# Half-array score products, two heads issued alternately, and stacked keys without a zero copy

## The chip, the cores and the metric

The kernel runs on all 8 cores of one Trainium2 chip. Every core computes 2 of the 16 sequences, with no exchange between cores. The metric is the device time of the slowest core, in microseconds (us).

## What is computed

The input x is 16 x 256 x 256, a second input ctx has the same shape. One layer of cross-attention and one of experts, cut to what matters:

```python
def mha(xq, xk, xv, Wq, bq, Wk, bk, Wv, bv, Wo, bo, causal):    # H = 16 heads of HD = 16
    q = einsum('bsd,hde->bhse', xq, Wq) + bq
    k = einsum('bsd,hde->bhse', xk, Wk) + bk
    v = einsum('bsd,hde->bhse', xv, Wv) + bv
    scores = einsum('bhqe,bhke->bhqk', q, k) / sqrt(HD)          # masked if causal
    out = einsum('bhqk,bhke->bhqe', softmax(scores), v)
    return concat_heads(out) @ Wo + bo

h   = mha(n, n, n, ..., causal=True)          # n = layernorm(x)
x   = x + mha(h, ctx, ctx, ..., causal=False)
y   = layernorm(x)
w   = top-2 of (y @ W_gate + b_gate), by value
x   = x + sum over 8 experts of w_e * (relu(y @ W1_e + b1_e) @ W2_e + b2_e)
```

## The kernel before

Each core has two images (q = 0, 1) and goes through four units u: the causal attention of image 0 and 1, then the second attention of image 0 and 1. Each unit has 16 heads; m counts halves of 8 heads. The order of all engines comes from one list of ticks written out by hand: `S_AT` says in which tick the scores of head g are made, `T_AT` in which the shifted scores of head n, `VALUES_AT` when four heads are multiplied with the values, `JOBS_AT` when projections and transposes (the jobs `q1`, `k1`, `v1`, `k2`, `mt`, `hd`, `ot` and so on) run. Every engine walks the same ticks in program order and waits on semaphores.

Queries and keys are split into a high and a low part in a 32-bit type and stacked, so that one product gives the sum of the partial products. The stack takes BLOCKS = 4 partitions an element, 64 partitions (ROWS) a head. `stack_q[q]` is [128, 8, 256]: an even head lies in partitions 0 to 63, the odd head of the pair in 64 to 127 of the same slot `at(h)`. `stack_k[q]` is [128, 8, 2, 256]: copy c holds the keys in the 64 partitions of parity c, and zeros in the other 64. A product over all 128 rows with copy h % 2 therefore picks one head. The fourth row of each block is -1 in the keys; once the row maxima are known, they are written into the matching rows of `stack_q` (`maxima`, a DMA of ScalarE's queue), and the same product gives the scores less the maximum.

What follows whom:
- GpSimd (`set_minus`, L411 to L417) fills `stack_k`: four times zeros over 128 partitions (L413) and four times -1 over 64 (L415), two of each an image. It also makes the reciprocal roots of the layer norms (`root`, L405) and later a causal mask on each exponential.
- SyncE's `fill_keys` (L338 to L346) sends six DMAs of 128 KB a unit from the staging buffer (which lies in the weights of the last two experts, `w_down`) to `stack_k`; `fill_queries` (L348 to L362) sends the queries. ScalarE may split the weights of expert 6 (`weight_high`, L488) only once the keys of the last unit have been moved.
- TensorE, in each tick: `scores` (L967, two 128x128 by 128x256 products into `s_bank`), then `shifted` (L980, two into `t_bank`), then values (L1001, 16 products of 32 output columns, four side by side in the array), then the jobs (L804, L812, L922 and others). `scores(g)` waits for the row maximum of head g - 2, `shifted(n)` for the exponential of head n - 2.
- VectorE takes the row maxima (L639 and L642 in the causal units, L635 in the others), ScalarE the exponentials (L499). Both read PSUM.
- In the first stage VectorE normalises x (`ln_normalise`, L623) for image 0, and again for image 1; TensorE transposes the result (L819) and projects it (L812, L804).

Of the kernel before, what the change touches and what calls it, by code (L numbers as in the profile page):

```python
# [55 lines left out]
OFFSET = BLOCKS - 1  # L56
KEY_DMAS = 2 * OFFSET
DMA_INC = 16
# [21 lines left out]
S_AT = {start + i: 8 * m + i for m, start in enumerate(S_START) for i in range(HALF)}  # L80
T_AT = {start + i: 8 * m + i for m, start in enumerate(T_START) for i in range(HALF)}


# [87 lines left out]
def build(nc, x, ctxT, watt, w12, wg, bcol, brow, b2, const, out):  # L171
    ctx = ExitStack()
    with ctx:
# [24 lines left out]

        stack_k = [sb(f"stack_k{q}", [P, HALF, 2, S], F32R) for q in range(B)]
        val = [sb(f"val{q}", [P, 2, H, 2 * HD], F32) for q in range(B)]  # L200
# [37 lines left out]
        def bank(name):  # L238
# [19 lines left out]
            sem(n) for n in ("w_hi", "w_lo", "w_lo_pool", "wg_split", "b2_split"))  # L258
        blocks_set, zero_set = sem("blocks_set"), sem("zero_set")
        minus_set = [sem(f"minus_set{q}") for q in range(B)]  # L260
# [48 lines left out]
        def _(sp):  # L309
# [21 lines left out]
            def fill_keys(u):  # L331

                q = u % B
                sp.wait_ge(minus_set[q], 2)
                if u >= B:
                    sp.wait_ge(st_done, H * (q + 1))

                name = "k1" if u < B else "k2"  # L338
                for r in range(OFFSET):
                    if r == 0:  # L340
                        sp.wait_ge(high[name], 2 * (q + 1))
                    elif r == K_LOW:
                        sp.wait_ge(read[name], 2 * (q + 1))
                    for c in range(2):
                        sp.dma_start(stack_k[q][ROWS * c + r:ROWS * (c + 1):BLOCKS, :, c, :].bitcast(F32),  # L345
                                     staging_k[ROWS * c:ROWS * (c + 1), r].bitcast(F32)).then_inc(filled_k, DMA_INC)  # L346

# [54 lines left out]
        def _(pool):  # L402
# [7 lines left out]

            def set_minus(q, c):  # L411

                nc.gpsimd.memset(stack_k[q][:, :, c, :].bitcast(F32), 0.0).then_inc(zero_set, 1)  # L413
                pool.wait_ge(zero_set, 2 * q + c + 1)
                nc.gpsimd.memset(stack_k[q][ROWS * c:ROWS * (c + 1), :, c, :].bitcast(F32), -1.0) \  # L415
                    .then_inc(minus_set[q], 1)
                pool.wait_ge(minus_set[q], c + 1)  # L417

# [19 lines left out]

            set_blocks()
            set_minus(0, 0)  # L440
            pool.wait_ge(const_in, 2 * DMA_INC)
            root(ln1, 0)
            set_minus(0, 1)
            root(ln1, 1)
            nc.gpsimd.memset(val[0][:], 1.0).then_inc(val_set[0], 1)
            nc.gpsimd.memset(val[1][:], 1.0).then_inc(val_set[1], 1)
            set_minus(1, 0)
            set_minus(1, 1)
            for tick in TICKS:
# [16 lines left out]
                if T_AT.get(tick, H * UNITS) < H * B:  # L466

                    n = T_AT[tick]
                    pool.wait_ge(exp_done, n + 1)
                    diagonal = prob[:, n % HALF, P:3 * P].rearrange("p (b q) -> p b q", b=2)  # L470
                    nc.gpsimd.affine_select(out=diagonal, in_=diagonal, compare_op=ALU.is_ge, fill=0.0, base=0,  # L471
                                            pattern=[[0, 2], [1, P]], channel_multiplier=-1).then_inc(masked, 1)
# [7 lines left out]
        def _(act):  # L480
# [9 lines left out]
            def exponent(n):  # L490
                m, h = n // 8, n % H
                act.wait_ge(st_done, n + 1)
                if n >= HALF and n % 4 == 0:
                    act.wait_ge(av_done, n // 4 - 1)
                elif n == 0:
                    act.wait_ge(ctx_split, B)
                    act.wait_ge(done["foldb"], 1)
                low = P if m // 2 < B else 0
                nc.scalar.activation(prob[:, h % HALF, low:], t_bank[n % 2][:, low:], ACT.Exp, scale=HD ** -0.5) \  # L499
                    .then_inc(exp_done, 1)  # L500
# [290 lines left out]
        def _(pe):  # L791
# [173 lines left out]
            def scores(g, c):  # L965
                h, q = g % H, g // H % B
                return nc.tensor.matmul(s_bank[g % 2][:, c * S:(c + 1) * S], stack_q[q][:, at(h), c * P:(c + 1) * P],  # L967
                                        stack_k[q][:, at(h), h % 2, :], start=True, stop=True)

# [7 lines left out]
            def shifted(n, c):  # L977
                h, u = n % H, n // H
                col = S * (1 - c if u < B else c)
                return nc.tensor.matmul(t_bank[n % 2][:, col:col + S],  # L980
                                        stack_k[u % B][:, at(h), h % 2, c * P:(c + 1) * P],
                                        stack_q[u % B][:, at(h), :], start=True, stop=True)

# [21 lines left out]
            for tick in TICKS:  # L1005
                g, n = S_AT.get(tick), T_AT.get(tick)
                if g is not None:
                    scores_wait(g)
                    scores(g, 0)
                    scores(g, 1).then_inc(s_done, 1)  # L1010
                if n is not None:
                    shifted_wait(n)
                    shifted(n, 0)
                    shifted(n, 1).then_inc(st_done, 1)
# [57 lines left out]
```

## Time and profile before

| | |
|---|---|
| Time, median of 3 runs | 175.15 us (174.99 to 176.21) |
| Profiled execution, slowest core | span 172.7 us (cores: 168.4 to 172.7) |
| TensorE busy | 150.5 us (87%), 1200 products |
| Weight loads | 130.4 us (76%) |
| VectorE | 108.4 us (63%) |
| ScalarE | 92.5 us (54%) |
| GpSimd | 75.0 us (43%) |
| Scores L967 | 128 products, 30.5 us |
| Shifted scores L980 | 128 products, 26.1 us |

The profile lists no time of its own for the profiled execution beyond its span; 2.45 us lie between that span and the median of the runs. TensorE's busy time is modelled from pipelined products, so a busy TensorE is not one at its peak. An average over the span mixes stages: up to about 36 us the inputs are prepared, up to about 121 us attention runs, and the rest is the experts. The granted TensorE clock is given as a share of full speed.

### The profile page before, as it was taken

To read this page: it belongs to the slowest core of one execution; us is meant where nothing else is said; L and a number is where in the kernel's file an instruction comes from. 1 tells how busy PE (TensorE), PEld (TensorE's weight loads), DVE (VectorE), ACT (ScalarE), POOL (GpSimd) and SP (SyncE) were. 2 spreads that over 40 slices of the span, in tenths; PEclk is the share of its full clock that TensorE was granted. 3 is DMA by queue.
4 is the path that set the end of the run, shared out by engine and by line. 5 is a ranking of instruction groups with operands and counts; after the bars stand their busy time and mean duration, and the time that the engine had idled before them with its cause. 6 is when DMAs were issued, how large, how long until landed. Compare 5 with 4: busy or idle time off the path is not lost.

```text
span 172.7 us, 3379 instructions; the slowest of 8 cores (168.4 to 172.7 us)
## 1 busy us (share of the span) xinstructions
PE 150.5 (87%) x1200; PEld 130.4 (76%) x1200; DVE 108.4 (63%) x323; ACT 92.5 (54%) x184; POOL 75.0 (43%) x89
## 2 busy tenths in 40 slices
PE   6426978838989899999699999999999999999991
PEld 5216977726976777886486868688999999999991
DVE  0396655559798995689658977620675754753343
ACT  2024126172578688974197868679463445544530
POOL 8463990239489888471220000103523423463320
PEclk9955559995699999999999999999999999999999
DMA  4899324898632545378618000000000000010001
GB/s 90 222 263 274 123 88 72 202 270 186 191 121 85 167 127 185 78 176 260 164 31 192 23 6 0 6 2 0 4 0 0 4 2 0 15 49 0 0 0 61
DMA packets 15707, 16.13 MB, mean 93 GB/s; under 512 B 1515, under 2 KB 14539, under 8 KB 15691
## 3 DMA queue, kind: packets, MB, share of 16 engines
q1 hardware_dynamic: 15611, 15.86, 35.0%
q8 instruction: 9, 0.15, 0.4%
q10 hardware_dynamic: 80, 0.07, 0.1%
q14 instruction: 7, 0.06, 0.1%
HBM read 7.98 MB, written 0.52 MB: 49 GB/s over the span
## 4 chain that ended last, share of the span: by engine, by line
PE 68%; DVE 11%; DMA 9%; SPq 4%; ACT 3%; issue 2%; POOL 0%; ACTq 0%; DVEq 0%; POOLq 0%
PE g_bank L804 20%; PE s_bank L804 10%; PE t_bank L980 8%; PE s_bank L967 8%; PE g_bank L812 7%; PE o_bank L1001 7%; DVE res L623 4%; DMA stack_q<-staging_q 3%; DMA cst<-in_const 3%; DMA stack_k<-w_down 3%; SPq L345 2%; PE g_bank L922 2%; SPq L361 1%; ACT prob L499 1%; DVE s_bank L642 1%
## 5 line engine op out<-in xcount | busy, mean ns | idle before, releaser
L499 ACT ACTIVATE prob<-t_bank 128x384 f32<-128x384 f32 (+1 forms) x64 | 32.8, 544 | 9.7 <-PE t_bank L980 7.6
L967 PE MATMUL s_bank<-stack_k,stack_q 128*128 128x256 f32 x128 | 30.5, 326 | 7.0 <-DVE mx L642 4.5
L967 PEld LDWEIGHTS s_bank<-stack_k,stack_q 128*128 128x128 f32 x128 | 20.4, 201 | 13.5 <-issue 9.0
L980 PE MATMUL t_bank<-stack_q,stack_k 128*128 128x256 f32 x128 | 26.1, 294 | 1.5 <-DMA stack_q<-mrow 1.2
L476 POOL TENSOR_TENSOR staging_q<-raw_own,staging_q 128x512 fp32r<-128x512 f32 x10 | 12.9, 1294 | 22.6 <-ACT staging_q L560 22.5
L980 PEld LDWEIGHTS t_bank<-stack_q,stack_k 128*128 128x128 f32 x128 | 19.4, 191 | 3.8 <-ACT prob L499 1.8
L635 DVE TENSOR_REDUCE mx<-s_bank 128x2 f32<-128x512 f32 x32 | 20.7, 686 | 2.0 <-PE s_bank L967 1.5
L804 PE MATMUL g_bank<-act_t,w_up 128*128 128x256 f32 x132 | 17.5, 283 | 0.0
L804 PEld LDWEIGHTS g_bank<-act_t,w_up 128*128 128x128 f32 x132 | 16.3, 188 | 0.7 <-issue 0.4
L812 PE MATMUL g_bank<-act_t,w_att 128*128 128x256 f32 x72 | 14.0, 354 | 2.5 <-DVE act_t L664 1.5
L405 POOL TENSOR_TENSOR rstd<-rstd,cst 128x2 f32<-128x2 f32 x4 | 3.1, 773 | 29.6 <-DVE rstd L618 27.2
L1001 PE MATMUL o_bank<-prob,val 128*32 128x256 f32 (+1 forms) x256 | 15.4, 358 | 0.0
L471 POOL TENSOR_SCALAR_AFFINE_SELECT prob<-prob 128x256 f32<-128x256 f32 x32 | 13.8, 449 | 3.5 <-ACT prob L499 3.2
L812 PEld LDWEIGHTS g_bank<-act_t,w_att 128*128 128x128 f32 x72 | 12.7, 258 | 3.3 <-issue 1.9
L642 DVE CUSTOM_DVE_ANT_0 s_bank<-s_bank,cst 128x256 f32<-128x256 f32 x32 | 14.9, 465 | 0.0
L725 DVE SCALAR_TENSOR_TENSOR sums<-g_bank,wexp,sums 128x256 f32<-128x256 f32 x20 | 8.8, 479 | 8.1 <-PE g_bank L804 7.9
L639 DVE CUSTOM_DVE_ANT_0 s_bank<-s_bank,cst 128x128 f32<-128x128 f32 x32 | 9.7, 303 | 3.8 <-PE s_bank L967 3.3
L577 ACT ACTIVATE staging_q<-g_bank,bias 128x512 fp32r<-128x512 f32 x8 | 5.4, 693 | 11.8 <-PE g_bank L812 6.8
L804 PE MATMUL g_bank<-w_down,staging_q 128*128 128x256 f32 x84 | 11.2, 282 | 0.0
L476 POOL TENSOR_TENSOR o_t<-x_in,o_t 128x512 fp32r<-128x512 f32 x5 | 6.5, 1290 | 10.2 <-ACT o_t L560 10.2
L1001 PEld LDWEIGHTS o_bank<-prob,val 128*32 128x32 f32 x256 | 6.7, 109 | 4.9
L804 PEld LDWEIGHTS g_bank<-w_down,staging_q 128*128 128x128 f32 x84 | 10.4, 188 | 0.0
(146 smaller groups left out, 288.4 us busy)
## 6 DMA issues: line engine op xcount, KB each, us to landing
stack_k<-w_down SPq DMA_DIRECT2D x24, 128.0 KB, 3.4
stack_q<-staging_q SPq DMA_DIRECT2D x8, 256.0 KB, 4.7
sums<-in_w SPq DMA_DIRECT2D x4, 512.0 KB, 5.1
raw_own<-in_w SPq DMA_DIRECT2D x4, 512.0 KB, 4.6
stack_q<-staging_q SPq DMA_DIRECT2D x16, 128.0 KB, 2.7
prob<-in_watt SPq DMA_DIRECT2D x3, 512.0 KB, 8.7
x_in<-in_x SPq DMA_DIRECT2D x2, 256.0 KB, 5.4
prob<-in_ctxT SPq DMA_DIRECT2D x1, 512.0 KB, 11.0
```

Source lines behind the costliest of these rows:

```text
L471: nc.gpsimd.affine_select(out=diagonal, in_=diagonal, compare_op=ALU.is_ge, fill=0.0, base=0, pattern=[[0, 2], [1, P]], channel_multiplier ...
L476: nc.gpsimd.tensor_tensor(hid[number % HIDDEN][:, LO], relu[number % HIDDEN][:], hid[number % HIDDEN][:, HI], ALU.subtract).then_inc(hid_l ...
L499: nc.scalar.activation(prob[:, h % HALF, low:], t_bank[n % 2][:, low:], ACT.Exp, scale=HD ** -0.5) \
L635: nc.vector.tensor_reduce(mx[q][:, :, col:col + 1], s[:, :].rearrange("p (c k) -> p c k", c=2), AX.X, ALU.max).then_inc(max_done, 1)
L639: nc.vector.tensor_tensor_reduce(out=s[:, 0:P], in0=s[:, 0:P], in1=cst[:, CAUSAL + P:CAUSAL + 2 * P], scale=1.0, scalar=-3e38, op0=ALU.add ...
L642: nc.vector.tensor_tensor_reduce(out=s[:, S:2 * S], in0=s[:, S:2 * S], in1=cst[:, CAUSAL:CAUSAL + 2 * P], scale=1.0, scalar=-3e38, op0=ALU ...
L725: ins = nc.vector.scalar_tensor_tensor(out=acc[q][:, t, :], in0=g[:, t, :], scalar=wexp[q][:, t, number % E:number % E + 1], in1=before_su ...
L804: last = nc.tensor.matmul(g[:, o * D:(o + 1) * D], still[:, a, c, o * P:(o + 1) * P], moving[:, b, c, :], start=(c == 0 and a == b), stop= ...
L812: last = nc.tensor.matmul(g[:, 0:S], weights[:, a, c, o * P:(o + 1) * P], data[:, b, c, :], start=(c == 0 and a == b), stop=(c == C2 - 1 a ...
L967: return nc.tensor.matmul(s_bank[g % 2][:, c * S:(c + 1) * S], stack_q[q][:, at(h), c * P:(c + 1) * P], stack_k[q][:, at(h), h % 2, :], st ...
L980: return nc.tensor.matmul(t_bank[n % 2][:, col:col + S], stack_k[u % B][:, at(h), h % 2, c * P:(c + 1) * P], stack_q[u % B][:, at(h), :], ...
L1001: last = nc.tensor.matmul(o_bank[32 * i:32 * i + 32, lo:base + S], val[q][:, c, h, :], src, start=(c == 0), stop=(c == 1), skip_group_chec ...
```

## The change

`stack_k` loses its second copy: both heads of a pair lie in one slot, as in `stack_q`, and the products take only the 64 partitions of their head. GpSimd fills an image's keys with one memset of -1 over 128 partitions and 2048 elements. SyncE moves the keys of both parities in one DMA of 32 partitions, so three a unit. In a tick with both kinds of scores TensorE issues them alternately, and both waits stand ahead of all four products. The shifted heads of three of the eight halves are taken with odd and even swapped, so that the two heads of such a tick always lie in different halves of the array; the mask and the exponential follow that order.

```diff
-KEY_DMAS = 2 * OFFSET
+KEY_DMAS = OFFSET
+T_ODD_FIRST = {0, 3, 6}
+def t_head(n):
+    return (n ^ 1 if n // 8 in T_ODD_FIRST else n) % H
+def row_half(h):
+    return slice(ROWS * (h % 2), ROWS * (h % 2 + 1))
...
-        stack_k = [sb(f"stack_k{q}", [P, HALF, 2, S], F32R) for q in range(B)]
+        stack_k = [sb(f"stack_k{q}", [P, HALF, S], F32R) for q in range(B)]
...
-                    for c in range(2):
-                        sp.dma_start(stack_k[q][ROWS * c + r:ROWS * (c + 1):BLOCKS, :, c, :].bitcast(F32),
-                                     staging_k[ROWS * c:ROWS * (c + 1), r].bitcast(F32)).then_inc(filled_k, DMA_INC)
+                    sp.dma_start(stack_k[q][r:P:BLOCKS, :, :].bitcast(F32),
+                                 staging_k[:, r].bitcast(F32)).then_inc(filled_k, DMA_INC)
...
-            def set_minus(q, c):
-                nc.gpsimd.memset(stack_k[q][:, :, c, :].bitcast(F32), 0.0).then_inc(zero_set, 1)
-                pool.wait_ge(zero_set, 2 * q + c + 1)
-                nc.gpsimd.memset(stack_k[q][ROWS * c:ROWS * (c + 1), :, c, :].bitcast(F32), -1.0) \
-                    .then_inc(minus_set[q], 1)
-                pool.wait_ge(minus_set[q], c + 1)
+            def set_minus(q):
+                nc.gpsimd.memset(stack_k[q][:].bitcast(F32), -1.0).then_inc(minus_set[q], 1)
...
-            set_minus(0, 0)
+            set_minus(0)
             pool.wait_ge(const_in, 2 * DMA_INC)
             root(ln1, 0)
-            set_minus(0, 1)
             root(ln1, 1)
             nc.gpsimd.memset(val[0][:], 1.0).then_inc(val_set[0], 1)
             nc.gpsimd.memset(val[1][:], 1.0).then_inc(val_set[1], 1)
-            set_minus(1, 0)
-            set_minus(1, 1)
+            set_minus(1)
...
             def scores(g, c):
                 h, q = g % H, g // H % B
-                return nc.tensor.matmul(s_bank[g % 2][:, c * S:(c + 1) * S], stack_q[q][:, at(h), c * P:(c + 1) * P],
-                                        stack_k[q][:, at(h), h % 2, :], start=True, stop=True)
+                rows64 = row_half(h)
+                return nc.tensor.matmul(s_bank[g % 2][:, c * S:(c + 1) * S],
+                                        stack_q[q][rows64, at(h), c * P:(c + 1) * P],
+                                        stack_k[q][rows64, at(h), :], start=True, stop=True)
...
                     scores_wait(g)
+                if n is not None:
+                    shifted_wait(n)
+                if g is not None and n is not None:
+                    scores(g, 0)
+                    shifted(n, 0)
+                    scores(g, 1).then_inc(s_done, 1)
+                    shifted(n, 1).then_inc(st_done, 1)
+                elif g is not None:
                     scores(g, 0)
                     scores(g, 1).then_inc(s_done, 1)
-                if n is not None:
-                    shifted_wait(n)
+                elif n is not None:
                     shifted(n, 0)
                     shifted(n, 1).then_inc(st_done, 1)
```

`shifted` changes as `scores` does, with h = t_head(n).

## Rows read from the trace of the kernel before

**Rows 1.** The page's first line

```profile
span 172.7 us, 3379 instructions; the slowest of 8 cores (168.4 to 172.7 us)
```

**Rows 2.** Windows: length, busy us (count) of PE, PEld, DVE, ACT, POOL, clock, DMA share, GB/s

```profile
50.00:60.00 10.00, 9.01 (x82) 6.96 (x81) 9.34 (x47) 7.15 (x18) 8.92 (x15) 1.00 0.48 144
90.00:100.00 10.00, 9.73 (x90) 7.66 (x88) 8.53 (x17) 8.09 (x16) 0.00 (x0) 1.00 0.45 105
```

**Rows 3.** Timelines, 74 to 90 us, of ScalarE and SyncE's queue: start, length, what [idle before]

```profile
86.25 0.63 ACT L488 ACTIVATE w_down<-sums 128x512 fp32r<-128x512 f32 x1 [2.98 <-DMA stack_k<-w_down]
...
77.46 4.38 SPq L345 DMA_DIRECT2D stack_k<-w_down  x6
```

**Rows 4.** One line, L623: ns min/median/max

```profile
L623 DVE TENSOR_SCALAR res<-x_in,mv,rstd x4: 1317/1914/1970, 8.0 to 20.3; 128x256 f32<-128x256 f32 x4
L623 DVE TENSOR_SCALAR x_in<-res,mv,rstd x4: 406/410/412, 111.4 to 137.9; 128x256 f32<-128x256 f32 x4
```

**Rows 5.** Timeline of VectorE, 4 to 30 us

```profile
8.04 3.75 DVE L623 TENSOR_SCALAR res<-x_in,mv,rstd 128x256 f32<-128x256 f32 x2 [2.87 <-POOL rstd L405]
...
19.05 3.21 DVE L623 TENSOR_SCALAR res<-x_in,mv,rstd 128x256 f32<-128x256 f32 x2
```

**Rows 6.** Timeline of GpSimd, 0 to 48 us

```profile
7.95 1.81 POOL L413 MEMSET stack_k<- 128x2048 f32 x1
9.81 1.83 POOL L415 MEMSET stack_k<- 64x2048 f32 x1
...
24.05 1.80 POOL L415 MEMSET stack_k<- 64x2048 f32 x1
```

**Rows 7.** Timelines of ScalarE and VectorE, 4 to 46 us

```profile
9.76 1.15 ACT L488 ACTIVATE w_att<-prob 128x512 fp32r<-128x512 f32 x2 [7.67 <-DMA prob<-in_watt]
13.06 0.60 ACT L525 ACTIVATE act_t<-g_bank 128x512 fp32r<-128x512 f32 x1 [2.16 <-PE g_bank L819]
...
13.69 0.69 DVE L664 TENSOR_TENSOR act_t<-g_bank,act_t 128x512 fp32r<-128x512 f32 x1 [0.71 <-ACT act_t L525]
```

**Rows 8.** Timeline of TensorE, 12 to 24 us

```profile
22.70 1.65 PE L812 MATMUL g_bank<-act_t,w_att 128*128 128x256 f32 x6 [0.99 <-DVE w_down L732]
```

**Rows 9.** Chain of waits in order of time: start, length, what

```profile
29.57 5.97 DMA stack_q<-staging_q
...
42.55 1.28 PE g_bank L812 x6
```

**Rows 10.** Windows of 2 us on core 0

```profile
26.00:28.00 2.00, 2.00 (x12) 1.70 (x11) 1.18 (x2) 0.94 (x2) 0.00 (x0) 0.98 0.00 0
36.00:38.00 2.00, 0.45 (x2) 0.30 (x2) 1.64 (x7) 2.00 (x5) 0.49 (x1) 1.00 1.10 256
42.00:44.00 2.00, 2.00 (x11) 2.00 (x11) 1.68 (x7) 0.50 (x2) 1.70 (x6) 0.50 0.85 261
```

**Rows 11.** Chain of waits, TensorE's steps in steady stretches and at borders

```profile
102.78 0.43 PE s_bank L967 x2
...
121.84 0.54 PE g_bank L905 x4
122.37 3.02 PE s_bank L804 x24
125.39 2.83 PE g_bank L804 x24
128.23 0.44 PE g_bank L922 x4
```

**Rows 12.** Groups by line and form: busy us, mean ns, idle before

```profile
L967 PEld LDWEIGHTS s_bank<-stack_k,stack_q 128*128 128x128 f32 x128 | 20.4, 201 | 13.5 <-issue 9.0 <-DVE mx L642 3.3 <-DVE mx L635 0.5
...
L1001 PE MATMUL o_bank<-prob,val 128*32 128x256 f32 x192 | 13.7, 387 | 0.0
```

**Rows 13.** One line, L980: what its engine idled for before it

```profile
  ACT prob L499: 2.0, 6
```

**Rows 14.** DMA issues: KB each, median us to landing

```profile
stack_q<-staging_q SPq DMA_DIRECT2D x8, 256.0 KB, 4.7
```

More of the change, by code:

```diff
@@ L258, in build @@
             sem(n) for n in ("w_hi", "w_lo", "w_lo_pool", "wg_split", "b2_split"))
-        blocks_set, zero_set = sem("blocks_set"), sem("zero_set")
+        blocks_set = sem("blocks_set")
         minus_set = [sem(f"minus_set{q}") for q in range(B)]
@@ L333, in fill_keys @@
                 q = u % B
-                sp.wait_ge(minus_set[q], 2)
+                sp.wait_ge(minus_set[q], 1)
                 if u >= B:
@@ L469, in _ @@
                     pool.wait_ge(exp_done, n + 1)
-                    diagonal = prob[:, n % HALF, P:3 * P].rearrange("p (b q) -> p b q", b=2)
+                    diagonal = prob[:, t_head(n) % HALF, P:3 * P].rearrange("p (b q) -> p b q", b=2)
                     nc.gpsimd.affine_select(out=diagonal, in_=diagonal, compare_op=ALU.is_ge, fill=0.0, base=0,
@@ L490, in exponent @@
             def exponent(n):
-                m, h = n // 8, n % H
+                m, h = n // 8, t_head(n)
                 act.wait_ge(st_done, n + 1)
@@ L977, in shifted @@
             def shifted(n, c):
-                h, u = n % H, n // H
+                h, u = t_head(n), n // H
+                rows64 = row_half(h)
                 col = S * (1 - c if u < B else c)
                 return nc.tensor.matmul(t_bank[n % 2][:, col:col + S],
-                                        stack_k[u % B][:, at(h), h % 2, c * P:(c + 1) * P],
-                                        stack_q[u % B][:, at(h), :], start=True, stop=True)
+                                        stack_k[u % B][rows64, at(h), c * P:(c + 1) * P],
+                                        stack_q[u % B][rows64, at(h), :], start=True, stop=True)
             def values(group):
```

## Prediction

> **What bounds the kernel now.** I read the page's head first, then the windows by stage, the chain of waits, the groups by line and last the timelines of single engines. The profiled execution spans 172.7 us [rows 1]; the median of the runs is 175.15 us, so 2.45 us lie around the span, and I sum changes against the span and add them to the median.
>
> The chain of waits falls into four stretches. Up to 36 us it runs through two VectorE normalisations, the first projections and the DMA that stacks the queries. From 36 to 57 us VectorE's row maxima set the pace: in 50 to 60 us it is busy 9.34 of 10 us [rows 2]. From 57 to 121 us the chain is nearly all TensorE, but VectorE has little room beside it (8.53 of 10 us in 90 to 100 us [rows 2]), and there is one hole where ScalarE waits 2.98 us for the key DMAs [rows 3]. From 121 us to the end it is the experts' products, which the change leaves alone.
>
> So the change can pay in three places: ahead of 36 us, in TensorE's work from 57 to 121 us as far as VectorE follows, and in the hole.
>
> **Part 1: GpSimd's fills, eight down to two.** The reader should see that the memsets on GpSimd hold VectorE up. The same normalisation (L623, 128x256) takes 1.3 to 1.97 us in the first stage and 0.41 us later [rows 4]. The first pair starts at 8.04 and takes 3.75 us, just as two fills run from 7.95 to 11.64; the second pair takes 3.21 us from 19.05, under the fills that go on to 25.85 [rows 5, 6].
> The SBUF page of the Trainium skill ("SBUF — State Buffer", Who interferes with whom) says a two-port VectorE operation and a GpSimd operation exclude each other for a whole instruction; the trace agrees (3.75 against 0.82 us).
>
> First pair: the fill set_minus(0, 1) is gone, so it takes 2 x 0.41 = 0.82 us and ends at 8.86, 2.93 us sooner. Next late are the weights: ScalarE's two copies run 9.76 to 10.91 us, and it must do them before it evacuates the transposes. Then come that 0.60 us copy and VectorE's 0.69 us subtraction, which ended at 14.38 before [rows 7]: 10.91 + 0.60 + 0.69 is 12.2, with waits between the engines 12.35. Gain 2.04 us, bounded by 0 and the full 2.93.
> Second pair: the one fill of image 1 follows the reciprocal root and two memsets, all 2.04 us earlier, and ends near 18.2 instead of 25.8. The pair, due at 17.0, is done near 19.0, ahead of TensorE's v1 block, which then ends at 21.70 - 2.04 = 19.66. TensorE's wait of 0.99 us before q1 [rows 8] goes. Together **-3.05**. The bounds are 0 (if the query DMA, 5.97 us to landing [rows 9], waits for traffic that does not move) and -3.9 (0.99 more than the full 2.93). The DMA engines move nothing from 26 to 28 us [rows 10], so I take the shift whole.
>
> **Part 2: four half-array products instead of four full ones.** In a steady stretch two 128x256 products take 0.24 us, 0.118 each (24 take 2.83) [rows 11]. Row halves side by side are not in this trace; column quarters are: 192 products of 387 ns each make 13.7 us of busy time [rows 12], so they run beside each other, loads too. If row halves do likewise, a tick with both scores and shifted scores costs two steps, not four: it saves 0.236 us. There are 43 such ticks, 10.1 us of TensorE. Between two ticks with shifted scores alone one more step (0.118) overlaps. The lower bound is no overlap, saving 0. I take full overlap, by the nearest row.
> The price is the change of array shape. Behind the column-tiled values the next pair takes 0.43 us where 0.24 (two steps of 0.118) is normal: +0.19. The four 8-row products L905 take 0.54 against 0.44 for four full-height transposes, and the 24 products behind them 3.02 against 2.83, so +0.10 and +0.19 [rows 11]. The old scores pay nothing against projections and transposes; the new ones pay at each such border. I take 0.20 a border (bounds 0 and 0.25).
> "TensorEngine Tiling (Array Packing)", Key Properties, in the Trainium skill, says that changing the tiling mode drains the engine while tiles of one mode work independently; the trace agrees as far as [rows 11] show it, 0.10 to 0.19 us a border, and by those numbers the sum below stands. The page "TensorE: Matmul & The Clock Gate" (Part 3) gives 3.07x for four row tiles; an estimate at that efficiency would save 0.165, not 0.236, a tick, and make the sum below +0.5 instead of -1.35 (175.7 us). No row here shows it.
>
> By ticks, counting from the schedule:
> - Ticks 9 to 12, at the lower clock (0.50 [rows 10]) and TensorE-bound (k2 takes 1.28 us for 6 products, 0.213 each [rows 9]): no overlap, 5 exposed borders. Loads are slower there too, so 0.3 each: **+1.5**.
> - Ticks 13 to 24: VectorE-bound, nothing gained. The scores now stand behind the wait for the exponential too; L980 waited 2.0 us for it in 6 places [rows 13]. Queued behind it are scores, and VectorE waits for those. Bounds 0 and 2.0; I take **+0.5**.
> - Ticks 25 to 42: 8 x 0.236 and 3 x 0.118 saved, 12 borders paid: -1.89 - 0.35 + 2.4 = **+0.2**.
> - Ticks 43 to 57: VectorE-bound, then the hole. SyncE issues three key DMAs instead of six (4.38 us for six [rows 3]), so the last is out 2.2 us sooner; bytes are the same, and 256 KB land in 4.7 us [rows 14]. Bounds 0 and -2.2; I take **-0.7**.
> - Ticks 58 to 62: 3 x 0.236 saved, 6 borders, partly in the hole: **+0.3**.
> - Ticks 63 to 78: 15 x 0.236 - 9 x 0.20 = -1.74 of TensorE, but VectorE idles only 1.47 of 10 us there [rows 2], partly for copies it must wait for: **-0.9**.
> - Ticks 79 to 91: 7 borders less 5 x 0.118: **+0.8**.
>
> Sum: -3.05 + 1.5 + 0.5 + 0.2 - 0.7 + 0.3 - 0.9 + 0.8 = -1.35. Span 171.35, median **173.8 us**. The other fills that go (1.8 us each on GpSimd [rows 6]) have no listener: they end at 25.85 us and are followed by an idle GpSimd; if something waited, each would be worth its 1.8.
>
> **Rivals.**
> (a) The borders cost nothing when only the row count halves. Then ticks 9 to 12 give 0, 25 to 42 -2.2, 58 to 62 -0.5, 63 to 78 -1.5 (VectorE faster by its waits, too), 79 to 91 -0.6: -3.05 + 0.5 - 2.2 - 0.7 - 0.5 - 1.5 - 0.6 = -8.05, **167.1 us**. For it: nothing in the trace shows this very shape, and the column count stays. Against it: the 8-row products pay on both sides [rows 11].
> (b) The halves do not overlap (for instance because weights load one after another: a load of 128 columns lasts 201 ns on average [rows 12], longer than the step of 118), while borders still cost. The sum loses 2.24 (ticks 25 to 42), 0.7 (58 to 62), 2.7 (63 to 78: +1.8 in place of -0.9) and 0.6 (79 to 91): -1.35 + 6.24 = +4.9, **180.0 us**, slower. It takes effect by shares: the sum is -1.35 + 6.24 x the share of the overlap lost, so the sign turns once less than 0.185 of the 0.236 us a tick is gained, and the kernel is slower by over 1% below 0.12.
> (c) The granted clock falls once more. Before, it was 1.00 in 36 to 38 us, where TensorE was busy 0.45 of 2 us, and 0.50 in 42 to 44 [rows 10], that is 2.4 and 1.2 GHz. Halving the scores in the VectorE-bound ticks 13 to 24 makes TensorE sparse there. At 0.213 instead of 0.118 us a product, 3.4 to 6.8 us at the low clock lose 1.5 to 3: about **176.0 us**.
> (d) The early gain is swallowed by the query DMA: 173.8 + 3.05 = **176.9 us**. Against it the idle DMA engines at 26 us.
>
> **How the numbers follow.** Forecast 0.42, (a) 0.13, (b) 0.13, (c) 0.24, (d) 0.08. A measurement tells about 1% here, 1.75 us. The forecast's own range is 172 to 175.5, so half of it is faster by over 1%; with (a) and a few cases of cheap borders in (c), faster 0.36. Half of the forecast and most of (c) are within: 0.37. (b), the worse end of (c) and of (d): slower 0.27. The range goes from 169.0 (borders at half their price, VectorE keeping up) to 179.5, which leaves out most of (a) and half of (b).
>
> **What would show it.** Right: L623 at 0.4 us in the first pair; q1 starting near 19.7 us; scores and shifted products starting within some 20 ns of each other, a both-tick at 0.24 us; the first pair after a projection 0.2 us late; the key wait under 2.98 us. Wrong: products still 118 ns apart (b), projections right behind scores with no gap (a), a clock of 0.5 between 46 and 60 us (c), the query DMA landing still at 35.5 us (d).

## The result, and the profile after

The changed kernel takes 179.87 us (median of 4 runs, 177.20 to 181.24) against 175.07 us for the kernel before (174.59 to 176.21) on the same chip. The ratio is 1.0172, with a 95% interval of 1.0088 to 1.0255: slower, by about 1 to 2.5%, where 173.8 us was forecast. All ratios in this document leave out slow runs, which are over 1.5% above the fastest of their kernel or have one die at a lower granted clock (two of the four here), so this one is smaller than the 1.027 of the medians. The profiled execution was the fastest of the four, 177.20 us.

The page of the changed kernel:

```profile
span 175.5 us, 3379 instructions; the slowest of 8 cores (171.6 to 175.5 us)
...
PE 155.2 (88%) x1200; PEld 124.5 (71%) x1200; DVE 102.6 (58%) x323; ACT 92.8 (53%) x184; POOL 64.4 (37%) x83
...
PEclk9965799975555599999659999999999999999999
...
L973 PE MATMUL s_bank<-stack_k,stack_q 64*128 64x256 f32 x128 | 33.2, 375 | 8.3 <-DVE mx L647 4.8
...
L988 PE MATMUL t_bank<-stack_q,stack_k 64*128 64x256 f32 x128 | 30.9, 370 | 0.0
```

VectorE is 5.8 us less busy and GpSimd 10.6 us, yet the span is 2.8 us longer than [rows 1]. What stands out is the line of the granted clock: from the tenth slice (a slice is 4.4 us) it reads 5 for five slices in a row, where the attention starts. The windows of the slowest core, 7, with the columns of [rows 2]:

```profile
36.00:38.00 2.00, 1.51 (x7) 0.70 (x6) 1.85 (x13) 0.00 (x0) 2.00 (x3) 0.81 0.98 158
...
42.00:44.00 2.00, 1.98 (x10) 1.46 (x9) 0.78 (x5) 1.14 (x2) 0.00 (x0) 0.50 0.28 98
...
48.00:52.00 4.00, 3.51 (x25) 2.26 (x28) 3.15 (x19) 3.26 (x8) 3.11 (x6) 0.50 0.10 36
...
50.00:60.00 10.00, 9.43 (x68) 5.88 (x68) 6.55 (x37) 6.23 (x15) 7.49 (x12) 0.50 0.35 109
...
87.00:91.00 4.00, 4.00 (x18) 3.06 (x17) 2.28 (x4) 2.80 (x6) 1.13 (x1) 0.50 0.26 53
...
90.00:100.00 10.00, 9.16 (x84) 6.23 (x84) 6.39 (x12) 6.93 (x13) 0.00 (x0) 0.91 0.46 104
```

In 50 to 60 us the clock was 1.00 and VectorE, busy for 9.34 us, set the pace [rows 2]. Now it is 0.50 (1.2 GHz), 68 products run instead of 82, and VectorE is busy for 6.55 us. The waits of that window, before and after (VectorE's step on the left waits for TensorE's product; us in total, times, longest):

```profile
DVE s_bank L639 <- PE s_bank L967: 0.5, 1, 0.5
...
DVE s_bank L644 <- PE s_bank L973: 3.5, 4, 1.4
```

VectorE waits 3.5 us for the scores instead of 0.5, so TensorE is the bound there. The clock does the same on all 8 cores. It stays at 0.50 from 34 to 37 us until 58 to 61 us (on core 3 from 30.3 us, with a break of 3.5 us), on core 7 from 37.2 to 61.1, where before it came back at 42 to 46.5 us. Four cores fall once more, for 3 to 7 us, between 83 and 92 us; before, two did.

To see where the time went I took, in each kernel's trace, the start of the first product of a head's scores, S0, S8 and so on, of the last shifted product (T63) and the end, each as the mean of the 8 cores:

| us | S0 | S8 | S12 | S25 | S32 | S45 | S48 | S63 | T63 | end |
|---|---|---|---|---|---|---|---|---|---|---|
| before | 29.8 | 39.6 | 44.1 | 56.1 | 71.7 | 81.9 | 90.0 | 102.9 | 115.1 | 171.0 |
| after | 26.9 | 37.1 | 43.2 | 58.0 | 73.8 | 84.3 | 92.3 | 104.8 | 117.4 | 173.5 |
| difference | -2.8 | -2.6 | -0.9 | +1.9 | +2.2 | +2.4 | +2.3 | +1.9 | +2.3 | +2.5 |

S8 opens tick 9, S12 tick 13, S25 tick 26, S32 tick 43, S45 tick 58, S48 tick 63 and S63 tick 78; T63 is in tick 91. The early gain of 2.8 us is there. It is lost between S8 and S25, first 1.6 us and then 2.8 us. The stretch from S12 to S25 holds tick 25 too: by ticks, 13 to 24 lose 2.4 us and 25 to 42 lose 0.7 us.

The start of the changed kernel, core 7. Timelines of VectorE, GpSimd and TensorE (start, length, what):

```profile
7.85 0.73 DVE L628 TENSOR_SCALAR res<-x_in,mv,rstd 128x256 f32<-128x256 f32 x2 [2.50 <-POOL rstd L416]
...
17.55 1.34 DVE L628 TENSOR_SCALAR res<-x_in,mv,rstd 128x256 f32<-128x256 f32 x2
```

```profile
7.12 0.69 POOL L416 TENSOR_TENSOR rstd<-rstd,cst 128x2 f32<-128x2 f32 x1 [4.05 <-DMA cst<-in_const]
...
16.63 1.80 POOL L424 MEMSET stack_k<- 128x2048 f32 x1
```

```profile
20.00 1.67 PE L817 MATMUL g_bank<-act_t,w_att 128*128 128x256 f32 x12
```

The first pair takes 0.73 us instead of 3.75 [rows 5], with no fill beside it; the second 1.34 instead of 3.21, beside the tail of the one fill left. `q1` starts at 20.00, not 22.70 [rows 8].

The chain of waits of the same core:

```profile
25.63 6.23 DMA stack_q<-staging_q
...
38.23 0.72 PE s_bank L973 x2
38.95 1.58 PE g_bank L817 x6
...
103.58 0.43 PE s_bank L973 x2
```

The query DMA lands at 25.63 + 6.23 = 31.86 us, 3.7 us sooner than before (29.57 + 5.97 [rows 9]). At 38.95 six `k2` products behind a pair of scores take 1.58 us, against 1.28 [rows 9], both at the low clock: that is the border, 0.30. The pair ahead of them takes 0.72 where two steps of 0.213 are 0.43.

TensorE's timeline, at the low clock and then at the full one:

```profile
57.96 0.58 PE L973 MATMUL s_bank<-stack_k,stack_q 64*128 64x256 f32 x1
57.97 0.58 PE L988 MATMUL t_bank<-stack_q,stack_k 64*128 64x256 f32 x1
...
63.75 0.38 PE L973 MATMUL s_bank<-stack_k,stack_q 64*128 64x256 f32 x1
63.75 0.38 PE L988 MATMUL t_bank<-stack_q,stack_k 64*128 64x256 f32 x1
63.97 0.28 PE L973 MATMUL s_bank<-stack_k,stack_q 64*128 64x256 f32 x1
63.97 0.47 PE L988 MATMUL t_bank<-stack_q,stack_k 64*128 64x256 f32 x2
64.09 0.47 PE L973 MATMUL s_bank<-stack_k,stack_q 64*128 64x256 f32 x2
```

A product of `s_bank` and one of `t_bank` start within 10 ns of each other. The second couple is 0.22 us behind the first, 0.10 of it paid for the border, and the third 0.12. So the overlap that was forecast is whole, loads included.

The hole before the last unit, timelines of ScalarE and of SyncE's queue:

```profile
86.15 0.63 ACT L493 ACTIVATE w_down<-sums 128x512 fp32r<-128x512 f32 x1 [1.88 <-DMA stack_k<-w_down]
```

```profile
78.00 1.90 SPq L356 DMA_DIRECT2D stack_k<-w_down  x3
```

Three key DMAs are issued in 1.90 us instead of six in 4.38, and ScalarE waits 1.88 instead of 2.98 us [rows 3]. The stretch from S32 to S45 is 0.2 us longer all the same.

### The profile page after: what moved, and what is told of

Read it like the earlier page. It is cut to its first block, busy times and chain, and to the rows that moved or that the text cites. A ratio compares the mean times of both kernels' runs of the same rounds, so it can differ in the third digit from the quotient of the medians.

```text
span 175.5 us, 3379 instructions; the slowest of 8 cores (171.6 to 175.5 us)
## 1 busy us (share of the span) xinstructions
PE 155.2 (88%) x1200; PEld 124.5 (71%) x1200; DVE 102.6 (58%) x323; ACT 92.8 (53%) x184; POOL 64.4 (37%) x83
## 4 chain that ended last, share of the span: by engine, by line
PE 69%; DVE 13%; DMA 8%; issue 3%; SPq 2%; ACT 2%; POOL 1%; DVEq 0%; ACTq 0%
PE g_bank L809 22%; PE s_bank L973 12%; PE s_bank L809 10%; PE g_bank L817 8%; PE o_bank L1009 7%; DMA prob<-in_watt 4%; DVE mx L640 4%; DMA stack_q<-staging_q 4%; PE t_bank L988 3%; PE g_bank L927 2%; DVE s_bank L647 1%; SPq L372 1%; DVE s_bank L644 1%; PE g_bank L952 1%; ACT staging_q L582 1%
## 5 line engine op out<-in xcount | busy, mean ns | idle before, releaser
L973 PE MATMUL s_bank<-stack_k,stack_q 64*128 64x256 f32 x128 | 33.2, 375 | 8.3 <-DVE mx L647 4.8
L973 PEld LDWEIGHTS s_bank<-stack_k,stack_q 64*128 64x128 f32 x128 | 22.0, 228 | 20.2 <-issue 13.1
L988 PE MATMUL t_bank<-stack_q,stack_k 64*128 64x256 f32 x128 | 30.9, 370 | 0.0
L988 PEld LDWEIGHTS t_bank<-stack_q,stack_k 64*128 64x128 f32 x128 | 20.5, 222 | 2.9 <-issue 1.5
L481 POOL TENSOR_TENSOR staging_q<-raw_own,staging_q 128x512 fp32r<-128x512 f32 x10 | 12.9, 1291 | 23.1 <-ACT staging_q L565 23.0
L1009 PE MATMUL o_bank<-prob,val 128*32 128x256 f32 (+1 forms) x256 | 16.7, 383 | 0.0
L817 PE MATMUL g_bank<-act_t,w_att 128*128 128x256 f32 x72 | 13.5, 341 | 3.4 <-DVE act_t L669 3.4
L647 DVE CUSTOM_DVE_ANT_0 s_bank<-s_bank,cst 128x256 f32<-128x256 f32 x32 | 14.9, 467 | 0.0
L817 PEld LDWEIGHTS g_bank<-act_t,w_att 128*128 128x128 f32 x72 | 11.7, 237 | 4.5 <-DVE w_att L611 3.6
L560 ACT ACTIVATE raw_own<-g_bank,bias 128x256 f32<-128x256 f32 x14 | 5.9, 471 | 8.6 <-PE g_bank L809 8.6
```

Source lines behind the costliest of these rows:

```text
L481: nc.gpsimd.tensor_tensor(hid[number % HIDDEN][:, LO], relu[number % HIDDEN][:], hid[number % HIDDEN][:, HI], ALU.subtract).then_inc(hid_l ...
L647: nc.vector.tensor_tensor_reduce(out=s[:, S:2 * S], in0=s[:, S:2 * S], in1=cst[:, CAUSAL:CAUSAL + 2 * P], scale=1.0, scalar=-3e38, op0=ALU ...
L817: last = nc.tensor.matmul(g[:, 0:S], weights[:, a, c, o * P:(o + 1) * P], data[:, b, c, :], start=(c == 0 and a == b), stop=(c == C2 - 1 a ...
L988: return nc.tensor.matmul(t_bank[n % 2][:, col:col + S], stack_k[u % B][rows64, at(h), c * P:(c + 1) * P], stack_q[u % B][rows64, at(h), : ...
L1009: last = nc.tensor.matmul(o_bank[32 * i:32 * i + 32, lo:base + S], val[q][:, c, h, :], src, start=(c == 0), stop=(c == 1), skip_group_chec ...
```

## The experiments

The working theory was that part 1 gains, borders lose as forecast, and the unforeseen loss is the clock, which falls because the half-array products leave the array less at work (near to rival (c), which blamed a TensorE with less to do). Against it stood: halves that don't overlap (rival (b)), the new order of issue and its waits, and the drained time at the borders as what pulls the clock down. All ratios are to the kernel before on the same chip. The last table has all runs together.

**1. The fills alone (e1_fills).** The kernel before, with the fills held back until VectorE is done:

```diff
+            pool.wait_ge(ln1, LN_STEPS)
             set_minus(0, 1)
...
+            pool.wait_ge(ln1, 2 * LN_STEPS)
             set_minus(1, 0)
```

> The kernel before, whole products and zero copies kept, but GpSimd's later fills of the key stacks wait until VectorE's normalisation of the image is done: part 1 of the prediction alone. If the fills hold VectorE up, the first two normalisations take 0.8 us each pair instead of 3.75 and 3.21, TensorE reaches q1 near 20 us instead of 22.7, and the time falls by 3.0 to 3.7 us, to 171.5 to 172.2 us. Rival: the earlier start moves the low-clock stretch (39.7 to 46.5 us before) and lengthens it, as in the changed kernel (37 to 61 us); then about 175 us or more.

174.00 us (10 runs) against 175.83, ratio 0.9937 (0.9891 to 0.9984). Repeated on another chip:

> e1 once more, on one chip with e8's kernel, to tell the two apart. If the moved fills are all of the gain: same as the chosen one, both 1.5 to 2 us below before.

173.99 us (6 runs) against 176.25, ratio 0.9877 (0.9818 to 0.9937). That is less than the 3.0 to 3.7 us expected. In the profiled executions (e1_fills against before) S0 comes 2.5 us sooner, but S8 only 1.9 and S12 to S45 1.8; another 1.0 comes between S45 and S48, from a cause that stays open, so that the end is 2.8 us sooner. So some 1.8 us of the early start reach the attention's later stages. The clock of its slowest core, core 1:

```profile
44.00:48.00 4.00, 3.31 (x20) 2.69 (x19) 3.35 (x19) 2.69 (x6) 2.07 (x4) 0.90 0.24 85
48.00:52.00 4.00, 3.91 (x36) 2.98 (x36) 3.89 (x23) 3.40 (x9) 3.53 (x6) 1.00 0.46 133
52.00:56.00 4.00, 3.07 (x37) 2.19 (x30) 3.52 (x14) 2.97 (x6) 4.00 (x8) 1.00 0.41 127
```

So the earlier start doesn't pull the clock down by itself.

**2. The order alone (e4_order).** Products over all 128 rows and the fills as before, but alternate issue, both waits ahead, and heads swapped.

```diff
+                if n is not None:
+                    shifted_wait(n)
+                if g is not None and n is not None:
+                    scores(g, 0)
+                    shifted(n, 0)
+                    scores(g, 1).then_inc(s_done, 1)
+                    shifted(n, 1).then_inc(st_done, 1)
```

> The kernel before with whole products, but issued alternately, both waits ahead and the odd-even swap, as in the changed kernel. If the order of waits is harmless: within 0.5 us of before, 175 us. If VectorE has to wait for scores that now stand behind the exponential (my +0.5 us, bound 2.0): 175.5 to 177 us, with more VectorE idle time before the row maxima.

176.81 us (10 runs) against 175.83, 1.0038 (0.9993 to 1.0082). S12 to S25 takes 12.1 us against 12.0 before. The wait for the exponential, now ahead of the scores, costs next to nothing there. Later it does cost: S48 to S63 takes 13.6 us instead of 12.9.

**3. Halves that can't overlap (e2_same_half).** The changed kernel, with the swap put so that both heads of a tick lie in the same half:

```diff
-T_ODD_FIRST = {0, 3, 6}
+T_ODD_FIRST = {1, 2, 4, 5, 7}
```

> The changed kernel with the odd-even swap inverted, so that both heads of a tick always lie in the same half of the array: half-array products, alternate issue and borders stay, the overlap goes. TensorE then streams as long as before the change, with half the rows at work. Theory that the clock follows how long TensorE streams: the clock is back at 1.00 soon after 47 us and the mean clock is 0.92 or more; time about 180 us by the lost overlap. Rival, that it follows how much of the array works: the clock stays low to 60 us or beyond, mean clock 0.88 or less, and 183 us or more.

186.76 us (4 runs) against 175.83, 1.0625 (1.0456 to 1.0795). TensorE's timeline on core 7:

```profile
80.00 0.28 PE L988 MATMUL t_bank<-stack_q,stack_k 64*128 64x256 f32 x1
80.12 0.28 PE L973 MATMUL s_bank<-stack_k,stack_q 64*128 64x256 f32 x1
...
80.28 0.28 PE L973 MATMUL s_bank<-stack_k,stack_q 64*128 64x256 f32 x1
80.40 0.28 PE L988 MATMUL t_bank<-stack_q,stack_k 64*128 64x256 f32 x1
```

Products in one half start 0.12 us apart, so the overlap in the changed kernel comes from the two halves. With it gone the loss against the kernel before is 6.3% instead of 1.7%, which refutes (b). TensorE now issues as many products one behind the other as before, and yet on seven cores the clock stays at 0.50 until 63 to 66.5 us (core 3: 53.6), and on all it dips again later (means of 0.853 to 0.908 by core). This is what was expected if the clock follows how much of the array works; a shorter streaming time alone is not what lowers it.

**4. Twice the pairs (e3_twice).** In the ticks below 25 with both kinds of scores (eleven; the expectation counts twelve), the four products are issued twice:

```diff
                 if g is not None and n is not None:
+                    if tick < 25:
+                        scores(g, 0)
+                        shifted(n, 0)
+                        scores(g, 1)
+                        shifted(n, 1)
                     scores(g, 0)
```

> The changed kernel, but in the ticks before 25 with both kinds of scores the four products are issued twice (the same results are written again). It adds 12 times 0.236 us of TensorE work in a stretch that VectorE bounds. Theory that a thinned-out TensorE keeps the clock low: clock back at 1.00 near 47 us, time 174 to 176 us. Rival, that the low clock comes from the borders or from the half-array products as such: the low stretch still lasts to 58 us or more, and the time is 180 to 182 us.

179.06 us (4 runs), 1.0161 (1.0029 to 1.0293). Windows of core 5:

```profile
44.00:48.00 4.00, 4.00 (x29) 3.43 (x28) 2.45 (x14) 2.19 (x4) 1.69 (x3) 0.50 0.05 16
48.00:52.00 4.00, 3.74 (x38) 2.80 (x36) 2.94 (x19) 2.63 (x6) 2.77 (x5) 0.79 0.39 131
52.00:56.00 4.00, 3.31 (x47) 2.63 (x49) 3.26 (x19) 3.59 (x8) 3.62 (x6) 1.00 0.18 34
```

More products bring the clock back at 48 to 52 us on all cores, some 10 us sooner than in the changed kernel. S12 to S25 takes 13.6 us instead of 14.8, and S8 to S12 is as long as in the changed kernel. The time lies between the two expectations (174 to 176, or 180 to 182 us): the clock comes back, but the time hardly moves.

**5. Where the halves are used.** Three kernels with stack_k's two copies, the fills as in experiment 1, and the changed order; only the ticks in which the products take 64 rows differ. The others take 128. Here is e5's; e6 has `12 < tick < 25` in its place and e7 `tick <= 12`:

```diff
+def rows_of(h, tick):
+    return slice(ROWS * (h % 2), ROWS * (h % 2 + 1)) if tick >= 25 else slice(0, P)
```

> Zero copies kept, GpSimd's fills moved as in e1, alternate issue; whole products up to tick 24, half-array products from tick 25 on. Theory that half-array work in the thin stretch up to tick 24 is what holds the clock down: clock back at 1.00 by 40 to 47 us, and from then on only my terms for ticks 25 to 91 count: 174 (e1) + 0.6 (order) + 0.4 by the borders, about 175 us. Rival, that half-array products lower the clock wherever they stand: a second low stretch near 83 to 92 us on most cores and 177 us or more.

> As e5, but half-array products in ticks 13 to 24 alone (12 overlapped pairs), whole ones elsewhere. It tells apart the thin pairs and the borders of ticks 9 to 12. If the pairs keep the array too idle: the clock comes back near 42 us, as in e1, and falls again between 46 and 60 us; time 176 to 178 us. If the borders ahead are to blame: clock as in e1, about 174.5 us.

> As e5, but half-array products in ticks 0 to 12 alone, where single scores alternate with projections: no overlap at all, only borders and half an array at work. If borders and half products there keep the clock from rising: low from about 35 us to 50 us or more, and 176 to 177.5 us, of which 1.5 us are the borders themselves. If the pairs of ticks 13 to 24 are to blame: the clock is back by 47 us and the time is near 175.5 us.

| | us, ratio | clock low until | S8 to S12 | S12 to S25 |
|---|---|---|---|---|
| e5, halves from 25 | 176.65, 1.0102 (0.9993 to 1.0211) | 38 to 42.5 | 4.9 | 12.0 |
| e6, halves in 13 to 24 | 176.26, 1.0045 (1.0002 to 1.0088) | up at 39 to 45, low again from 43 to 50 until 55 to 62 | 4.9 | 13.6 |
| e7, halves in 0 to 12 | 176.04, 1.0042 (0.9997 to 1.0087) | 45 to 52 | 6.4 | 12.7 |
| changed kernel, everywhere | 179.87, 1.0172 (1.0088 to 1.0255) | 58 to 61 | 6.2 | 14.8 |

Halves in ticks 0 to 12 pay the borders between S8 and S12 (+1.5 over e5) and hold the clock down for some 7 us more (47.5 against 40.7 us, means of the cores). Halves in ticks 13 to 24 bring it down again after it had risen. Only with both is it low right through. e6 came out as its first theory had it. e7's clock comes back between its two cases (50 us or more, or by 47), and its time is at the lower end of the first. e5 has the second low stretch of its rival, and a time just under the rival's 177 us. The clock also fell once more with halves in the later ticks; the windows of e5, core 0, whose clock was 1.00 up to 83.4 us:

```profile
83.00:87.00 4.00, 3.67 (x15) 3.03 (x16) 2.28 (x4) 2.88 (x7) 1.04 (x1) 0.56 0.28 54
87.00:91.00 4.00, 4.00 (x31) 2.97 (x29) 1.24 (x3) 1.25 (x3) 0.00 (x0) 0.59 0.68 151
```

Seven of its eight cores show this stretch, against none in e1_fills, one in e10_fills_again (the same kernel), one in e4_order and two in the kernel before, and S45 to S48 takes 9.2 us, where e1_fills takes 7.2. It begins at the hole before the last unit (on core 0 TensorE was busy 0.85 of the 1.4 us ahead of it), and no run tells whether the half products or their borders make it more frequent there.

**6. Halves without overlap or borders without halves (e9_same_13_24, e12_borders_13_24).** Two things in ticks 13 to 24 could still be what lowers the clock: that a product covers half the rows, or the drained time at the borders. e9 is e6 with the swap of experiment 3, so that its products run one behind the other like whole ones. e12 has whole products everywhere, and one short product of 64 rows by 64 columns ahead of each tick's scores, which pays the borders:

```diff
+                if g is not None and 12 < tick < 25:
+                    nc.tensor.matmul(s_bank[g % 2][:, 0:64], stack_q[q][row_half(g), at_h, 0:P],
+                                     stack_k[q][row_half(g), at_h, g % 2, 0:64], start=True, stop=True)
```

> As e6 (half-array products in ticks 13 to 24 alone, fills moved), but with the swap inverted, so that they do not overlap: TensorE streams as long as with whole products, with few borders, and only the share of the array differs from e1. If the clock follows that share: low between 46 and 60 us again, and 176 us or more. If it follows the streaming time, and e2 fell by its borders: clock at 1.00 from 44 us on, and 174 to 174.7 us.

> The kernel before with the fills moved, products over all 128 rows everywhere, alternate issue, and in ticks 13 to 24 one more product ahead of each tick's scores: 64 rows, 64 columns, overwritten by the scores. So each tick pays the two changes of array shape of the half products, and nearly all of its streaming is still over 128 rows. Compared by the stretch from head 12 to head 25 of the scores, mean of the cores: whole products 12.1 us (e5_full_early), half products without overlap 14.9 us (e9_same_13_24). Theory A (the clock falls because 64-row products leave the array less at work): the clock rises at 38 to 45 us and stays up, as in the whole-product kernels, and the stretch takes 12.1 us plus at most 12 ticks x 0.25 of borders and the extra product as far as VectorE does not cover them, 12.1 to 13.5; time 174.5 to 176. Theory B (it falls because of the drained time at the borders): the clock falls again at 43 to 50 us on most cores and the stretch takes 14 us or more; time 177 or more.

e9: 180.29 us (4 runs) against 176.25. e12: 177.96 us (4 runs) against 176.75; there is no ratio with an interval for either, so these two are read by their traces. Windows of e9, core 5:

```profile
44.00:48.00 4.00, 3.59 (x18) 2.57 (x18) 3.34 (x20) 2.56 (x7) 3.69 (x6) 0.73 0.23 67
48.00:52.00 4.00, 3.52 (x24) 2.65 (x26) 2.58 (x17) 2.73 (x7) 2.61 (x5) 0.50 0.22 77
52.00:56.00 4.00, 3.34 (x32) 2.24 (x28) 2.54 (x15) 1.71 (x5) 2.87 (x5) 0.50 0.45 133
```

Windows of e12, core 6, the slowest of its cores:

```profile
44.00:48.00 4.00, 4.00 (x21) 3.20 (x19) 3.07 (x16) 2.29 (x5) 2.07 (x3) 0.81 0.39 124
48.00:52.00 4.00, 3.95 (x24) 3.06 (x23) 3.11 (x19) 2.94 (x7) 2.75 (x5) 1.00 0.50 133
52.00:56.00 4.00, 4.00 (x35) 2.97 (x34) 2.94 (x15) 2.58 (x7) 3.72 (x6) 1.00 0.32 89
```

On all 8 cores of e9 the clock rises at 40 to 45 us and falls again at 43 to 49; S12 to S25 takes 14.9 us. On all 8 cores of e12 it comes back at 38 to 45.5 us and stays at 1.00 from there to beyond 60; the stretch takes 13.2 us. That is 1.1 over whole products (12.0 in e5): the price of the borders and the short products where VectorE covers most of it, at full clock. By stretch and clock this is theory A; the median of 177.96 us is above its 176, and its two fastest runs (176.81 and 176.88) lie between the ranges of the two theories.

The stretch in which e9's slowest core lost the clock, at 45.8 us, can be laid beside the same ticks of e5, where the products are whole. First e9, core 5, then e5, core 2:

```profile
42.80:45.80 3.00, 2.54 (x16) 1.93 (x16) 2.64 (x17) 2.25 (x5) 1.69 (x3) 1.00 0.39 128
...
42.50:45.50 3.00, 2.50 (x16) 2.04 (x16) 2.90 (x18) 2.28 (x6) 2.24 (x4) 1.00 0.07 22
```

Both start 16 products in 3 us and are busy for 2.5 us. In e5 the clock then stays at 1.00 up to 82.8 us. So neither TensorE's busy time nor the number of its products tells the two apart; the height of the products does. Borders don't lower the clock here (e12 has two in each of the twelve ticks, more than e9); 64-row products in the place of 128-row ones do, even at equal streaming time.

**7. Halves only where they should pay (e8_chosen).** e1_fills, with half products issued alternately in ticks 30, 31 and 63 to 69 only and the old order elsewhere, measured twice:

```diff
+HALF_TICKS = {30, 31, *range(63, 70)}
```

> Built to beat both: e1 with the old order of issue, half-array products in ticks 30, 31 and 63 to 69 alone, runs that stand behind values and meet only one border. 9 times 0.236 us of TensorE less for 2 borders of 0.2, of which VectorE lets through perhaps half: 0.5 to 1 us below e1, 173.0 to 173.5 us. Rival, that VectorE or the clock takes it all: 174.0 us, as e1.

> e8 once more beside e1's kernel. If the overlapped pairs of ticks 30, 31 and 63 to 69 give anything: 0.5 us or more below it. If VectorE keeps the pace there, as the stage from the 48th to the 63rd head shows (13.0 us against 12.9 in e1): no difference, and the 1.2 us between the two medians was chance.

172.81 us (4 runs) against 175.06, 0.9876 (0.9799 to 0.9952); then 173.71 us (6 runs), 0.9856 (0.9805 to 0.9907), beside e10's 173.99 on the same chip. It beats the kernel before and the changed one by more than the intervals, as the fills alone do; that the overlap adds something is not shown (0.28 us between the two medians on that chip, where 0.5 was expected).

All profiled executions, as means of the 8 cores:

| us | S8 to S12 | S12 to S25 | S45 to S48 | S48 to S63 | end | clock, by core |
|---|---|---|---|---|---|---|
| before | 4.5 | 12.0 | 8.2 | 12.9 | 171.0 | 0.921 to 0.960 |
| after | 6.2 | 14.8 | 8.1 | 12.5 | 173.5 | 0.879 to 0.901 |
| e1_fills | 4.6 | 12.0 | 7.2 | 12.9 | 168.2 | 0.930 to 0.959 |
| e2_same_half | 6.2 | 16.5 | 9.5 | 14.6 | 180.4 | 0.853 to 0.908 |
| e3_twice | 6.1 | 13.6 | 8.1 | 12.7 | 173.1 | 0.894 to 0.940 |
| e4_order | 4.6 | 12.1 | 6.7 | 13.6 | 171.6 | 0.927 to 0.965 |
| e5_full_early | 4.9 | 12.0 | 9.2 | 12.5 | 170.7 | 0.920 to 0.967 |
| e6_half_13_24 | 4.9 | 13.6 | 7.0 | 13.6 | 171.9 | 0.902 to 0.920 |
| e7_half_0_12 | 6.4 | 12.7 | 6.6 | 13.6 | 170.7 | 0.902 to 0.949 |
| e8_chosen | 4.6 | 12.0 | 7.1 | 13.0 | 167.1 | 0.930 to 0.957 |
| e9_same_13_24 | 4.8 | 14.9 | 7.3 | 13.6 | 173.9 | 0.885 to 0.917 |
| e10_fills_again | 4.5 | 12.0 | 7.3 | 12.9 | 167.8 | 0.930 to 0.959 |
| e11_chosen_again | 4.5 | 12.0 | 7.2 | 12.6 | 167.5 | 0.938 to 0.969 |
| e12_borders_13_24 | 4.9 | 13.2 | 7.0 | 13.6 | 171.0 | 0.922 to 0.969 |

e6's profiled execution took 178.23 us, 2 us over its median, so its 13.6 may be a little high; e9, whose profiled execution lies below its median, shows the same fall of the clock.

## Why the prediction was wrong

By its own steps, forecast against the table of stages:

- Part 1, -3.05: measured -2.8 at S0. L628 at 0.37 us each, `q1` at 20.00 (forecast 19.7), the DMA landing 3.7 us sooner. The mechanism is right and the size nearly so, and (d), which has the query DMA still landing at 35.5 us, falls. In time it is worth less than forecast: e1_fills keeps 1.8 of its 2.5 us past S12, and runs 0.6 to 1.2% faster, 1.1 to 2.2 us.
- Overlap of the halves, 0.236 us a tick: right, starts within 10 ns. With that (b) falls; that the measured 179.87 us lies beside its 180.0 is chance. The argument from [rows 12] compared 387 ns with a busy time of 13.7 us, but records of whole products overlap as well (128 of 326 ns each in 30.5 us); what carries it is 13.7 / 192 = 0.071 us a product, under the step of 0.118. The Trainium skill's 3.07x for four row tiles ("TensorE: Matmul & The Clock Gate", Part 3) was weighed against it; here two row tiles gave two steps of 0.12 us for four products, without that loss.
- Borders, 0.20 at full clock and 0.3 at the low: right. The pair at 103.58 takes 0.43 us, as with the old column-tiled border [rows 11], and `k2` 0.30 more. Five borders in ticks 9 to 12 were to cost +1.5; measured +1.6. With that (a) falls.
- **Ticks 13 to 24, "VectorE-bound, nothing gained", +0.5 (bounds 0 and 2.0): the step that failed.** Measured +2.8 from S12 to S25, +2.4 in ticks 13 to 24 alone, both beyond the upper bound. It took for granted that VectorE goes on setting the pace. It did at 2.4 GHz (9.34 busy us in 50 to 60); at 1.2 GHz TensorE sets it, and VectorE's busy time became 6.55 us. The bound from the wait for the exponential was aimed at the wrong cost; e4_order, which has that wait and whole products, takes 12.1 us in this stretch. By e12, about 1.1 us can be borders that VectorE doesn't cover, and the other 1.7 is left for the clock; this split is an estimate by difference. The step also put the borders of these ticks at nothing.
- Rival (c) named the fall of the clock and its place, with 24%, but at 3.4 to 6.8 us of low clock, and its reason was a TensorE with less to do. Counted from where the clock came back before (42 to 46.5), it stayed low for 12 to 19 us more, and in e9 it fell with as much to do as with whole products. That its 1.5 to 3 us of loss hold the 1.7 is partly luck, as the stretch was so much longer. It also left out that ticks 0 to 12 take part (e7), and that the clock can fall once more near 85 us (e5).
- Ticks 25 to 42, +0.2: measured +0.3 from S25 on, and +0.7 with tick 25, which lay at the low clock. Nearly right.
- Ticks 43 to 57, -0.7: measured +0.2. The SyncE queue was 2.5 us shorter and ScalarE's wait 1.1 us, but the scores after it didn't start sooner; e1_fills, with the old six DMAs, takes the same 10.2 us there as the kernel before.
- Ticks 58 to 62, +0.3: measured -0.1. Ticks 63 to 78, -0.9: measured -0.4. Ticks 79 to 91, +0.8: measured +0.4. Small misses that add up to -0.3.

The measured steps add up to +2.5 us on the mean core, and the slowest core's span grew by 2.8. The medians differ by 4.8, and the profile caught the fastest run; the other 2.0 us stand in no trace. In the run of 179.70 us the slowest core took 178.0 us at a mean clock of 0.884, while its fastest took 169.8 at 0.906; where in it the clocks fell is not recorded. The cores start their low stretches at different times, and the slowest one sets the metric.

What stays open: whether the clock follows the share of the array that a product covers, or some other property of the 64-row form. e2, e9 and e12 only exclude the streaming time and the borders. e12's short products also add a little work of their own (64 columns to the 1024 of a tick), and e9's share of the loss can't be given in time with an interval.

## What to carry to other kernels

A change that lets TensorE's products cover fewer rows can lower its clock, here even with as many products and as much busy time, and then the stretch isn't bound by what bound it before. So when an edit thins out TensorE's work where another engine is the bound, work out that stretch a second time at the low clock, and take that as a case of its own. Split a change into its parts before keeping it: here the fills alone were worth -0.6% to -1.2%, and the score products cost more than that.

## What the runs showed of the hardware that was not expected

- The granted clock fell with 64-row products at equal streaming time (e9: 0.50 from 49 to 55 us on all cores, after 3 us with 16 products and 2.54 busy us at 1.00 on core 5, where e5 kept 1.00 with 16 whole ones and 2.50), and it stayed at 1.00 with the borders alone (e12). "TensorEngine Tiling (Array Packing)", Key Properties, in the Trainium skill, says that a change of mode drains the engine; the traces agree, with 0.10 to 0.19 us at full clock and 0.29 to 0.30 at the low one, and this drained time is not what lowered the clock.
- Two row halves of the array run a 32-bit 64x128 by 64x256 product each with starts 0 to 10 ns apart and at the step of a single one (0.12 us), loads included. In one half they stand 0.12 us apart (e2).
- With half-array work in ticks 25 and later the clock was 0.50 for 3 to 7 us between 80 and 91 us on seven cores (e5), against none in e1_fills and one in e10_fills_again; whether the halves or their borders do it is not separated there.
